# Two graph-attention layers on one chip: masks and queries of the first layer in halves, and a new order of the work between the layers and at the end

## The chip, the cores and the metric

One Trainium2 chip, eight cores. Each core computes one of the eight batch elements with the same program; no core waits for another. The time is the device time in microseconds (us) of the slowest core, as the median over several executions.

## The reference, cut to what matters

```python
# x (8, 1024, 128), adj (1024, 1024) of 0/1, shared by all batch elements; 4 heads of 32
def layer0(x):                       # per batch element
    q, k, v = x @ Wq.T + bq, x @ Wk.T + bk, x @ Wv.T + bv      # split in 4 heads
    s = clip(q @ k.T / sqrt(32), -10, 10)                      # 1024 x 1024 per head
    s = where(adj_chunked == 0, -10, s)
    out = (per-chunk softmax over 128 keys, @ v, summed over the 8 chunks) @ Wo.T + bo + x
    return (out - mean) * rsqrt(var + 1e-5) * gamma + beta     # first norm
def layer1(x):
    q, k, v = ...                                              # as above, other weights
    s = where(adj == 0, -inf, q @ k.T / sqrt(32))
    return softmax(s over 1024 keys) @ v @ wo.T + bo
x = layernorm(x + layer0(x))                                   # second norm
x = layernorm(x + layer1(x))
```

## The kernel before, in words

Everything is written by hand, engine by engine, with semaphores: the order of the code of an engine is the order in which it runs, and each instruction that waits holds back all that stands behind it on its engine. 128 tokens are a tile, T = 8 tiles.

**Layer 0** keeps the scores transposed (keys on the partitions, queries along the row). Its 8 query tiles form four blocks (`BLOCKS`: 4, 2, 1 and 1 tiles), and a block is worked off in steps of 512 query columns: 16 steps (`STEPS`), the first eight on block 0. Step s makes 4 heads x 512 scores on TensorE (`score0`, L433), clipped and masked on VectorE in two units of 1024 (`clip`, L722), exponentiated on ScalarE (`exp0`, L972). TensorE then sums over the keys with a matrix of ones (`sums`, L449) and multiplies by the values (`mix0`, L468); ScalarE takes the inverse of the sums as a logarithm (`log_sums`, L978) and an exponential (`inverse_sums`, L982); VectorE multiplies by it (`scale`, L731, for step s - 2 behind the clips of step s), and GpSimd adds the steps of a block (`add`, L1129, `fold`, L1156). TensorE's order is: scores of step s + 1, a projection if one is due, mix of s - 1, sums of s. Projections share PSUM banks by the table `FILLS` (name, bank, engine that takes the result out). The masks are 0/1 integers in DRAM; those of the first two key tiles come as integers into `adj_int` over SyncE's queue and are turned into clip masks by VectorE (L702), the others come over GpSimd's queue, cast to bf16, and are turned in place (L707).

**The norm of a block** (`project_out0`, L393): residual, mean and variance (`take_stats`, L744, `take_moments`, L750), 1/sqrt on ScalarE as logarithm and exponential (`deviation`, L1033 and L1035), then gamma and beta, then a second mean and variance, a second deviation, and the normalised x1. For blocks 0 and 1 the elementwise part lies on GpSimd (`affine`, L1139 to L1145, and `normalise0`, L1152), one tile after the other with two column operands; for blocks 2 and 3 it lies on VectorE (`off_mean`, L766, `affine`, L773, `normalise0`, L789). `NORM_ORDER` lists the norms in the order in which they are done.

**Between the layers** TensorE transposes x1 (`turn_x1`, L380, "T1.n"), ScalarE copies it out (L987), TensorE projects keys and queries of layer 1 (`project1`, L371, "K1.n", "Q1.n"; values, L367, "V1.n"), ScalarE takes them out (L992, L999). SyncE copies the queries to other partitions by DMA (`q_moved`), so that four heads of scores run side by side. The first query tile's scores come in two halves: `half_scores` (L484) needs tiles 0 to 3 of x1, `other_half_scores` (L492) all of it; VectorE masks them and finds the row maxima (L796, L803).

**Layer 1** has 32 units (8 query tiles x 4 heads) in 16 pairs p: scores (`score1`, L509), mask and row maximum on VectorE (`mask_max`, L813), exponential on ScalarE (L1010), 8 transposes per unit on TensorE (`turn`, L527), copied out by VectorE (L825) or ScalarE (L1020) through three rotating banks (`SLOTS`), product with the values (`mix1`, L547). For each group of tiles (`GROUPS`: 2, 2, 2, 1, 1) the inverse sums are spread by GpSimd, transposed (`turn_inverse`, L563), multiplied in by VectorE (`norm_context`, L842), projected (`project_out1`, L571), given the residual (L849) and normalised.

Two waits of the code that the steps below speak of:

```python
def score0(s):                                  # TensorE
    if s:
        pe.wait_ge(l0_clipped, 2 * s - 1)
def second_stats(part):                         # VectorE
    if part < 2:
        dve.wait_ge(pool_affined[part], 3)
```

## Time and profile before

| | us |
|---|---|
| median of 3 runs (168.55 to 171.72) | 168.97 |
| the profiled execution | 169.53 |
| its span, slowest core (core 5) | 167.7 |
| spans of the eight cores | 164.1 to 167.7 |
| TensorE busy | 147.4 (88%) |
| VectorE busy | 128.6 (77%) |
| ScalarE busy | 118.7 (71%) |
| GpSimd busy | 51.4 (31%) |

The profiled execution took 169.53 us, of which the span from the first to the last instruction of the slowest core is 167.7 us and 1.8 us lie around it. PE is TensorE, PEld its weight load, DVE VectorE, ACT ScalarE, POOL GpSimd, SP SyncE. In the timeline and the waits, "[0.53 <-PE psum L433]" says that the engine had been idle for 0.53 us and that TensorE's instruction of line 433 ended the wait. PEclk is the clock that TensorE was granted, as a share of 2.4 GHz: 1.00 is 2.4 GHz, 0.50 is 1.2 GHz.

### The profile page before, as it was taken

Reading aid. Unit: us, or ns where it says so; the run is one execution under the profiler, and the core shown is the slowest. Engines: PE = TensorE matmul, PEld = TensorE weight load, DVE = VectorE, ACT = ScalarE, POOL = GpSimd, SP = SyncE. Lnnn points to the kernel's source line nnn. Section 1 sums busy time; section 2 is a strip of 40 time slices with the busy share of each in tenths; the row PEclk is TensorE's granted clock in tenths of the full one; section 3 lists DMA queues with packets and bytes.
Section 4 is the critical chain, followed back from the end, with each engine's and each line's share of the span. In section 5 each row is a group of like instructions: output and inputs, shape, how many; then the busy total and the mean of one; then the engine's idle time right before and its main releaser. Section 6 shows DMA issues by size and latency. Waiting matters only on the chain. (4 is left out here: it accounts for less than half of the span.)

```text
span 167.7 us, 4190 instructions; the slowest of 8 cores (164.1 to 167.7 us)
## 1 busy us (share of the span) xinstructions
PE 147.4 (88%) x1660; PEld 84.8 (51%) x1660; DVE 128.6 (77%) x247; ACT 118.7 (71%) x209; POOL 51.4 (31%) x64
## 2 busy tenths in 40 slices
PE   7857899999999747993878989999999999999890
PEld 2431232233356326572332776767767677676660
DVE  1359697999999948667154899977989798979743
ACT  3266898899987947666132877888969986998522
POOL 7600035664553894995700000010002100210020
PEclk9999999999999995699555799999999999999997
DMA  4999980999300000000001000020000100010002
GB/s 138 235 148 127 255 149 0 150 140 157 62 4 0 4 0 4 0 2 8 8 7 44 2 0 4 0 63 4 2 4 0 35 0 4 2 35 0 0 4 62
DMA packets 8323, 7.80 MB, mean 47 GB/s; under 512 B 2416, under 2 KB 6512, under 8 KB 8304
## 3 DMA queue, kind: packets, MB, share of 16 engines
q0 software_dynamic: 4976, 3.93, 18.4%
q1 hardware_dynamic: 3328, 3.61, 7.7%
q8 instruction: 13, 0.21, 0.6%
q14 instruction: 6, 0.05, 0.1%
HBM read 10.42 MB, written 0.52 MB: 65 GB/s over the span
## 5 line engine op out<-in xcount | busy, mean ns | idle before, releaser
L722 DVE SCALAR_TENSOR_TENSOR stage<-psum,clip_mask 128x1024 f32<-128x1024 f32 x32 | 37.8, 1216 | 4.0 <-issue 2.0
L972 ACT ACTIVATE ring<-stage 128x1024 f32<-128x1024 f32 x32 | 33.7, 1053 | 10.1 <-DVE stage L722 10.1
L1010 ACT ACTIVATE stage<-stage,row_max 128x1024 f32<-128x1024 f32 x32 | 36.5, 1149 | 3.6 <-DVE row_max L803 3.0
L813 DVE CUSTOM_DVE_ANT_0 stage<-psum,bias_mask 128x1024 f32<-128x1024 f32 x28 | 33.2, 1221 | 5.4 <-issue 4.4
L527 PEld LDWEIGHTS psum<-ident,stage 128*128 128x128 f32 x256 | 28.2, 143 | 12.4 <-ACT stage L1010 9.1
L527 PE MATMUL psum<-ident,stage 128*128 128x128 f32 x256 | 32.9, 282 | 0.0
L1020 ACT ACTIVATE ring<-psum 128x512 f32<-128x512 f32 x34 | 18.4, 596 | 10.8 <-PE psum L527 10.8
L433 PE MATMUL psum<-q,k 32*128 32x128 f32 (+2 forms) x256 | 19.3, 420 | 4.9 <-DVE stage L722 4.6
L1129 POOL TENSOR_TENSOR context_sum<-context_sum,scaled 128x512 f32<-128x512 f32 x11 | 14.1, 1283 | 29.3 <-DVE scaled L731 29.1
L1166 POOL TENSOR_TENSOR spread_inv<-inv_sum,ones 128x256 f32<-128x256 f32 (+1 forms) x5 | 2.6, 527 | 65.0 <-DVE inv_sum L832 65.0
L825 DVE COPY ring<-psum 128x512 f32<-128x512 f32 x30 | 19.6, 685 | 1.7 <-PE psum L527 1.7
L468 PE MATMUL psum<-ring,v_tok 128*32 128x128 f32 (+2 forms) x256 | 18.0, 403 | 2.4 <-DVE scaled L731 1.5
L433 PEld LDWEIGHTS psum<-q,k 32*128 32x128 f32 x256 | 10.2, 202 | 18.3 <-DVE stage L722 16.5
L449 PE MATMUL psum<-ring,ones 128*32 128x512 f32 x128 | 17.7, 625 | 1.2 <-ACT v_tok L966 0.8
L547 PE MATMUL psum<-ring,v_tok 128*32 128x128 f32 x512 | 17.3, 276 | 0.0
L509 PE MATMUL psum<-k,q 32*128 32x512 f32 x56 | 16.7, 675 | 0.3 <-DMA q_moved<-q 0.2
L509 PE MATMUL psum<-k,q_moved 32*128 32x512 f32 x56 | 16.7, 675 | 0.0
L547 PEld LDWEIGHTS psum<-ring,v_tok 128*32 128x32 f32 x512 | 13.0, 109 | 3.0 <-ACT ring L1020 1.8
L978 ACT ACTIVATE inverse<-psum 128x512 f32<-128x512 f32 x16 | 9.4, 587 | 4.2 <-PE psum L449 4.1
L468 PEld LDWEIGHTS psum<-ring,v_tok 128*32 128x32 f32 x256 | 6.7, 116 | 9.1 <-DVE scaled L731 4.1
L731 DVE TENSOR_TENSOR scaled<-psum,inverse 128x512 f32<-128x512 f32 x13 | 8.9, 683 | 1.6 <-PE psum L468 1.6
L982 ACT ACTIVATE inverse<-inverse 128x512 f32<-128x512 f32 x16 | 9.9, 620 | 0.0
(104 smaller groups left out, 164.6 us busy)
## 6 DMA issues: line engine op xcount, KB each, us to landing
bias_mask<-adj POOLq DMA_DIRECT2D x1, 2048.0 KB, 16.9
clip_mask<-adj_t POOLq DMA_DIRECT2D x5, 256.0 KB, 12.9
c_in<-pack_c SPq DMA_DIRECT2D x1, 640.0 KB, 8.1
adj_int<-adj_t SPq DMA_DIRECT2D x1, 512.0 KB, 5.9
clip_mask<-adj_t POOLq DMA_DIRECT2D x1, 512.0 KB, 14.0
x_tok<-x SPq DMA_DIRECT2D x1, 512.0 KB, 11.4
b_in<-pack_b SPq DMA_DIRECT2D x1, 448.0 KB, 8.0
a_in<-pack_a SPq DMA_DIRECT2D x1, 386.5 KB, 3.0
```

The costliest lines, as they stand in the source:

```text
L433: mm = pe.matmul(pair_banks(2 * s + h // 2)[:, h % 2, at:at + width(s)], k0[rows, kt * P:(kt + 1) * P], q0[rows, queries(s)], start=True, ...
L449: mm = pe.matmul(bank(sum_bank(s))[HD * h:HD * (h + 1), :], ones[:, :], ring[:, 2 * (s % RING) + h // 2, h % 2 * HALF:(h % 2 + 1) * HALF], ...
L468: mm = pe.matmul(bank(mix_bank(s))[HD * h:HD * (h + 1), at:at + width(s)], v_tok[0][:, kt, HD * h:HD * (h + 1)], ring[:, 2 * (s % RING) + ...
L509: mm = pe.matmul(bank(2 * i + moved), q1[moved][rows, cols], k1[rows, moved * HALF:(moved + 1) * HALF], start=True, stop=True)
L527: mm = pe.transpose(slot_bank(f"T{u}.{c}")[:, t * P:(t + 1) * P], stage[:, u % STAGE, (4 * c + t) * P:(4 * c + t + 1) * P], ident[:, :])
L547: mm = pe.matmul(target[HD * h:HD * (h + 1), qt % 4 * P:(qt % 4 + 1) * P], v_tok[1][:, kt, HD * h:HD * (h + 1)], ring[:, (HEADS * qt + h) ...
L722: dve.scalar_tensor_tensor(out=stage[:, u % STAGE, :].rearrange("p (h n) -> p h n", h=2), in0=pair_banks(u), scalar=0.5, in1=mask_of(s)[:, ...
L813: dve.tensor_tensor_reduce(out=stage[:, u % STAGE, :], in0=psum[:, 2 * (u % 2):2 * (u % 2) + 2, :].rearrange("p b n -> p (b n)"), in1=bias ...
L825: dve.tensor_copy(ring[:, u % TURNED, c * HALF:(c + 1) * HALF], slot_bank(name)).then_inc(copied["dve"], 1)
L972: act.activation(ring[:, u % (2 * RING), :], stage[:, u % STAGE, :], ACT.Exp, scale=EXP_SCALE0).then_inc(l0_exped, 1)
L1010: act.activation(stage[:, u % STAGE, :], stage[:, u % STAGE, :], ACT.Exp, bias=row_max[:, u:u + 1], scale=-1.0, accum_out=row_sum[:, u:u + ...
L1020: act.activation(ring[:, u % TURNED, c * HALF:(c + 1) * HALF], slot_bank(name), ACT.Copy).then_inc(copied["act"], 1)
```

## The change

The parts that the diff shows, in the order of time:

- The integer masks of the first two key tiles come in two transfers with a semaphore each, and VectorE turns them in two instructions, the second one behind the first two clips. The first four query tiles are projected in two pieces of 256 columns and taken out in two pieces.
- The projection of the second half of the keys (K0.1) stands one step earlier on TensorE, and VectorE takes it out instead of ScalarE.
- GpSimd's `affine` and `normalise0` work with tensor-tensor instructions over a whole block (mean and deviation spread along the row), and only the one that multiplies by the deviation waits for it. One `fold` goes; TensorE's projection of block 3 adds two pieces instead.
- `deviation(1)`, the second bias mask, and the order of everything between the layers are moved; the transposes of x1 go behind the projection of block 2, T1.1 and T1.2 behind `half_scores`, the values V1.0 ahead of `other_half_scores`.
- At the end R3 (transposed inverse sums of tile 6) goes behind mix(6,1), O3 ahead of R4, VectorE's last copies behind the norm of group 3's context; the last tile's residual is added by TensorE, and its statistics and its normalisation read PSUM.

```diff
 FILLS = (
-    [("K0.first", 6, "act"), ("Q0.0", 7, "dve"), ("K0.rest", 4, "act"), ("V0.0", 6, "act"), ("K0.1", 7, "act"),
+    [("K0.first", 6, "act"), ("Q0.0", 7, "dve"), ("Q0.half", 5, "dve"), ("K0.rest", 4, "act"), ("V0.0", 6, "act"), ("K0.1", 7, "dve"),
...
-            sp.dma_start(adj_int[:, :, :], adj_t_view[:, 0:2, 0:HALF]).then_inc(first_adj_loaded, DMA)
+            for kt in range(2):
+                sp.dma_start(adj_int[:, kt, :], adj_t_view[:, kt, 0:HALF]).then_inc(first_adj_loaded[kt], DMA)
...
+                    for part, start in ((name, 0), ("Q0.half", 2 * P)):
+                        pe.matmul(bank_of(part)[:, 0:2 * P], w_t["Q0"], x_t[0][:, start:start + 2 * P], start=True, stop=True)\
+                          .then_inc(filled, 1)
...
@@ VectorE, the steps of layer 0 @@
                     clip(2 * s + 1)
+                    if s == 0:
+                        make_first_clip_mask(1)
...
+                if s == 1:
+                    take_keys0("K0.1", (4, 8))
...
+                if s == 16:
+                    make_bias_masks(2, 4)
...
@@ ScalarE, the steps of layer 0 @@
-                if s == 12:
-                    deviation(0)
+                if s in (12, 14):
+                    deviation(s // 2 - 6)
...
@@ GpSimd @@
             def affine(part):
                 n, (t0, t1) = 2 * part, tiles(part)
+                at, done = y[:, t0:t1, :], pool_affined[part]
                 pool.wait_ge(moments_made, moments_by(n))
+                pool.tensor_tensor(at, at, spread_tokens(moments[:, n, 0:t1 - t0, 0], t1 - t0), ALU.subtract).then_inc(done, 1)
+                pool.wait_ge(done, 1)
+                pool.tensor_tensor(at, at, spread(row_of(GAMMA), t1 - t0), ALU.mult).then_inc(done, 1)
                 pool.wait_ge(rstd_made, moments_by(n))
-                for t in range(t0, t1):
-                    last = pool.tensor_scalar(y[:, t, :], y[:, t, :], moments[:, n, t - t0, 0:1], rstd[:, n, t - t0:t - t0 + 1],
-                                              ALU.subtract, ALU.mult)
...
+                pool.wait_ge(done, 2)
+                pool.tensor_tensor(at, at, spread_tokens(rstd[:, n, 0:t1 - t0], t1 - t0), ALU.mult).then_inc(done, 1)
+                pool.wait_ge(done, 3)
+                pool.tensor_tensor(at, at, x_beta[:, t0:t1, :], ALU.add).then_inc(done, 1)
...
             def normalise0(part):
+                pool.tensor_tensor(at, at, spread_tokens(moments[:, n, 0:t1 - t0, 0], t1 - t0), ALU.subtract).then_inc(done, 1)
                 pool.wait_ge(rstd_made, moments_by(n))
...
+                pool.tensor_tensor(x_tok[:, t0:t1, :], at, spread_tokens(rstd[:, n, 0:t1 - t0], t1 - t0), ALU.mult)\
+                    .then_inc(x1_made[part], 1)
...
-            fold(scaled[:, (STEPS - 2) % SCALED, :], P, 5)
...
@@ ScalarE, behind the last step @@
+            deviation(4)
             take_turned_x1(0)
-            deviation(4)
+            deviation(5)
+            deviation(3)
             deviation(6)
             take_keys1("K1.0")
             take_queries1("Q1.0")
-            deviation(3)
-            deviation(5)
             deviation(7)
+            take_queries1("Q1.1")
...
@@ VectorE, the end @@
             add_residual1(2)
-            copy_turned(UNITS - 2, 0)
             invert(4)
+            group_stats(2)
+            norm_context(3)
+            copy_turned(UNITS - 2, 0)
             copy_turned(UNITS - 1, 0)
-            norm_context(3)
-            group_stats(2)
             add_residual1(3)
+            group_stats(3)
             norm_context(4)
-            group_stats(3)
-            add_residual1(4)
+            normalise1(3)
             group_stats(4)
-            normalise1(3)
             normalise1(4)
```

How the instructions stand on two engines, before and after. Line numbers of the second piece are those of the changed file: L380 there is L371 before (a projection of layer 1), L389 is L380 (a transpose of x1), L411 to L421 are L402 to L411 (the output projections of blocks 2 and 3).

TensorE before, from the transposes of block 0's x1 (T1.0) to K1.1 and Q1.1, which one row holds:

```order
L380 MATMUL psum<-ident,x_tok 128x128 x4
L468 MATMUL psum<-ring,v_tok 32x128 x16
L402 MATMUL psum<-x_bo,ident 128x128
L405 MATMUL psum<-b_in,context_sum 128x128
L402 MATMUL psum<-x_bo,ident 128x128
L408 MATMUL psum<-b_in,scaled 128x128
L411 MATMUL psum<-b_in,scaled 128x128 x4
L371 MATMUL psum<-x_t,c_in 128x512
L371 MATMUL psum<-x_t,c_in 128x128
L380 MATMUL psum<-ident,x_tok 128x128 x3
L484 MATMUL psum<-k,q 128x512 x4
L371 MATMUL psum<-x_t,c_in 128x384 x2
```

TensorE in the changed kernel, the same place (K1.0, Q1.0, first half of the scores, Q1.1, T1.1 and T1.2, K1.1, T1.3, K1.2, V1.0, second half):

```order
L389 MATMUL psum<-ident,x_tok 128x128 x4
L411 MATMUL psum<-x_bo,ident 128x128
L418 MATMUL psum<-b_in,scaled 128x128 x2
L421 MATMUL psum<-b_in,scaled 128x128 x4
L380 MATMUL psum<-x_t,c_in 128x512
L380 MATMUL psum<-x_t,c_in 128x128
L494 MATMUL psum<-k,q 128x512 x4
L380 MATMUL psum<-x_t,c_in 128x384
L389 MATMUL psum<-ident,x_tok 128x128 x3
L380 MATMUL psum<-x_t,c_in 128x384
L389 MATMUL psum<-ident,x_tok 128x128
L380 MATMUL psum<-x_t,c_in 128x128
```

The scores (L484, then L494) no longer stand behind T1.1 and T1.2 but ahead of them, Q1.1 comes ahead of K1.1, and T1.0 stands behind the last mix and the projection of block 2. Behind the last row shown of before come T1.3, K1.2 and L492, the second half of the scores; behind the last row shown the changed kernel has L376 (V1.0), then L502, the second half of the scores.

TensorE before, from the projection O2 to the last one:

```order
L571 MATMUL psum<-c_in,normed 128x128 x2
L563 MATMUL psum<-ident,spread_inv 128x128
L547 MATMUL psum<-ring,v_tok 32x128 x16
L527 MATMUL psum<-ident,stage 128x128 x16
L547 MATMUL psum<-ring,v_tok 32x128 x16
L563 MATMUL psum<-ident,spread_inv 128x128
L547 MATMUL psum<-ring,v_tok 32x128 x16
L571 MATMUL psum<-c_in,normed 128x128
L547 MATMUL psum<-ring,v_tok 32x128 x16
L571 MATMUL psum<-c_in,normed 128x128
```

TensorE in the changed kernel, the same place (L587 is a projection, L558 a mix, L574 a transpose of the inverse sums, L538 the transposes of a pair, L584 the residual of the last tile):

```order
L587 MATMUL psum<-c_in,normed 128x128 x2
L558 MATMUL psum<-ring,v_tok 32x128 x32
L574 MATMUL psum<-ident,spread_inv 128x128
L538 MATMUL psum<-ident,stage 128x128 x16
L587 MATMUL psum<-c_in,normed 128x128
L574 MATMUL psum<-ident,spread_inv 128x128
L558 MATMUL psum<-ring,v_tok 32x128 x32
L584 MATMUL psum<-x_bo,ident 128x128
L587 MATMUL psum<-c_in,normed 128x128
```

The transpose R3 stood directly behind O2; now two mixes stand between them, and the last transposes of a pair come behind it.

## Rows read from the trace of the kernel before

**Rows 1.** The page, part 2, the span of the slowest core in 40 equal slices
```profile
PE   7857899999999747993878989999999999999890
...
PEclk9999999999999995699555799999999999999997
```

**Rows 2.** Spans and mean granted clock of the cores
```profile
core 5: 167.7 us, clock 0.933
...
die 1 (median of its cores): 164.6 us, clock 0.973
```

**Rows 3.** Timeline of core 5, the start: start, length, what, idle time before
```profile
8.36 2.36 DVE L722 SCALAR_TENSOR_TENSOR stage<-psum,clip_mask 128x1024 f32<-128x1024 f32 x2 [0.53 <-PE psum L433]
...
12.50 0.43 DVE L707 TENSOR_SCALAR clip_mask<-clip_mask 128x1024 bf16<-128x1024 bf16 x1 [1.79 <-DMA clip_mask<-adj_t]
...
17.21 1.06 PE L468 MATMUL psum<-ring,v_tok 128*32 128x512 f32 x8 [0.90 <-ACT k L960]
...
20.30 2.36 DVE L722 SCALAR_TENSOR_TENSOR stage<-psum,clip_mask 128x1024 f32<-128x1024 f32 x2 [1.26 <-PE psum L433]
```

**Rows 4.** Timeline of core 5, GpSimd and who waits for it, steps 12 to 14
```profile
55.25 3.46 POOL L1139 TENSOR_SCALAR y<-y,moments,rstd 128x128 f32<-128x128 f32 x4 [2.63 <-ACT rstd L1035]
...
58.79 1.29 POOL L1143 TENSOR_TENSOR y<-y,c_in 128x512 f32<-128x512 f32 x1
...
61.46 0.87 DVE L744 BATCH_NORM_STATS2 stats<-y 128x6 f32<-128x128 f32 x4 [2.37 <-POOL y L1145]
...
63.91 2.09 PE L433 MATMUL psum<-q,k 32*128 32x128 f32 x32 [2.83 <-DVE stage L722]
```

**Rows 5.** The page, part 5: groups, busy us and mean ns of one, idle before
```profile
L972 ACT ACTIVATE ring<-stage 128x1024 f32<-128x1024 f32 x32 | 33.7, 1053 | 10.1 <-DVE stage L722 10.1
...
L978 ACT ACTIVATE inverse<-psum 128x512 f32<-128x512 f32 x16 | 9.4, 587 | 4.2 <-PE psum L449 4.1
...
L982 ACT ACTIVATE inverse<-inverse 128x512 f32<-128x512 f32 x16 | 9.9, 620 | 0.0
```

**Rows 6.** Timeline of core 5, the last steps of layer 0
```profile
70.62 0.42 DVE L738 TENSOR_TENSOR y<-psum,x_bo 128x256 f32<-128x256 f32 x1 [1.57 <-PE psum L393]
...
74.04 0.69 DVE L731 TENSOR_TENSOR scaled<-psum,inverse 128x512 f32<-128x512 f32 x1 [1.56 <-PE psum L468]
```

**Rows 7.** Timeline of core 5, between the layers
```profile
76.98 0.67 ACT L992 ACTIVATE k<-psum,a_in 128x512 f32<-128x512 f32 x1
...
78.90 1.61 POOL L1152 TENSOR_SCALAR x_tok<-y,moments,rstd 128x128 f32<-128x128 f32 x2 [1.55 <-ACT rstd L1035]
...
79.88 0.30 PE L380 MATMUL psum<-ident,x_tok 128*128 128x128 f32 x1 [2.84 <-POOL x_tok L1152]
...
90.39 0.75 DVE L803 CUSTOM_DVE_ANT_0 stage<-psum,bias_mask,half_max 128x512 f32<-128x512 f32 x1 [4.40 <-PE psum L492]
```

**Rows 8.** Windows of 2 us (start, length, busy, PEclk, DMA): core 1, then core 5
```profile
84.00:86.00 2.00, 1.02 (x5) 0.38 (x3) 1.27 (x6) 1.36 (x4) 0.00 (x0) 1.00 0.00 0
...
84.00:86.00 2.00, 2.00 (x5) 0.90 (x3) 1.98 (x8) 0.58 (x1) 0.00 (x0) 0.50 0.00 0
```

**Rows 9.** Timeline of core 5, the first masks of layer 1
```profile
96.13 0.69 DVE L691 TENSOR_TENSOR v_tok<-psum,c_in 128x512 f32<-128x512 f32 x1
...
100.87 0.69 DVE L712 TENSOR_SCALAR bias_mask<-bias_mask 128x2048 bf16<-128x2048 bf16 x1
```

**Rows 10.** The chain that ended last, in order of time: start, length, what
```profile
103.89 1.14 PE psum L509 x8
...
154.28 0.62 PE psum L571 x4
...
155.76 0.30 PE psum L563
...
162.88 0.30 DVE normed L842
...
163.82 0.30 DVE y L849
```

More of the change, by code:

```diff
@@ L109, in turn_slots @@
         for g, (_, end) in enumerate(GROUPS):
-            if p == 2 * end + 1:
+            if p == 2 * end + 1 and g < 3:
                 slots.append((f"R{g}", "act"))
@@ L345, in project_queries0 @@
                 bank_free(name)
-                pe.matmul(bank_of(name), w_t["Q0"], x_t[half], start=True, stop=True).then_inc(filled, 1)
+                if half:
+                    pe.matmul(bank_of(name), w_t["Q0"], x_t[1], start=True, stop=True).then_inc(filled, 1)
+                else:
+                    for part, start in ((name, 0), ("Q0.half", 2 * P)):
+                        pe.matmul(bank_of(part)[:, 0:2 * P], w_t["Q0"], x_t[0][:, start:start + 2 * P], start=True, stop=True)\
+                          .then_inc(filled, 1)
             def project_values0(half):
@@ L406, in project_last_out0 @@
                 else:
-                    pe.wait_ge(l0_folded, 5)
-                    pe.matmul(target, scaled[:, (STEPS - 2) % SCALED, 0:P], w_t["O0"], start=False, stop=False)
+                    pe.wait_ge(l0_folded, 4)
+                    for k in range(2):
+                        pe.matmul(target, scaled[:, (STEPS - 2) % SCALED, k * P:(k + 1) * P], w_t["O0"], start=False, stop=False)
                     pe.wait_ge(l0_scaled, STEPS)
@@ L567, in project_out1 @@
                 name = f"O{g}"
+                slot_free(name)
+                last = GROUPS[g][1] == T
+                if last:
+                    pe.wait_ge(x1_biased, 2)
+                    pe.matmul(slot_bank(name)[:, 0:P], ident[:, :], x_bo[:, T - 1, :], start=True, stop=False)
                 pe.wait_ge(l1_normed, g + 1)
-                slot_free(name)
                 for i in range(GROUPS[g][1] - GROUPS[g][0]):
                     mm = pe.matmul(slot_bank(name)[:, i * P:(i + 1) * P], normed1[:, g % 2, i * P:(i + 1) * P], w_t["O1"],
-                                   start=True, stop=True)
+                                   start=not last, stop=True)
                 mm.then_inc(l1_turned, 1)
@@ L581, in _ @@
             fill("Q0.0")
+            fill("Q0.half")
             project_queries0(0)
@@ L617, in _ @@
                     project_out0(1)
+            mix0(STEPS - 1)
+            fill("O0.2")
+            project_last_out0(2)
             pe.wait_ge(l0_logged, STEPS - 1)
@@ L631, in _ @@
             project1("Q1.0")
+            half_scores()
+            fill("Q1.1")
+            project1("Q1.1")
+            pe.wait_ge(l0_scaled, STEPS - 1)
             fill("T1.1")
@@ L636, in _ @@
             turn_x1(2)
-            half_scores()
             taken_from("T1.2")
@@ L648, in _ @@
             project1("K1.2")
+            fill("V1.0")
+            project1("V1.0")
             other_half_scores()
@@ L651, in _ @@
             turn(0)
-            fill("V1.0")
-            project1("V1.0")
             turn(1)
@@ L665, in _ @@
                 for g, (_, end) in enumerate(GROUPS):
-                    if p == 2 * end + 1:
+                    if p == 2 * end + 1 and g < 3:
                         turn_inverse(g)
@@ L682, in take_queries0, with take_keys0 @@
             def take_queries0(half):
-                name = f"Q0.{half}"
+                parts = [("Q0.1", 0, HALF)] if half else [("Q0.0", 0, 2 * P), ("Q0.half", 2 * P, HALF)]
+                for name, start, end in parts:
+                    dve.wait_ge(filled, filled_by(name))
+                    dve.tensor_scalar(q0[:, half * HALF + start:half * HALF + end], bank_of(name)[:, 0:end - start], b_col["Q0"], Q0_SCALE,
+                                      ALU.add, ALU.mult).then_inc(taken["dve"], 1)
+            def take_keys0(name, k_tiles):
                 dve.wait_ge(filled, filled_by(name))
-                dve.tensor_scalar(q0[:, half * HALF:(half + 1) * HALF], bank_of(name), b_col["Q0"], Q0_SCALE, ALU.add, ALU.mult)\
-                   .then_inc(taken["dve"], 1)
+                dve.tensor_scalar(k0[:, k_tiles[0] * P:k_tiles[1] * P], bank_of(name)[:, 0:(k_tiles[1] - k_tiles[0]) * P],
+                                  b_col["K0"], None, ALU.add).then_inc(taken["dve"], 1)
             def take_values1(name):
@@ L1089, in _ @@
                 for g, (_, end) in enumerate(GROUPS):
-                    if p == 2 * end + 1:
+                    if p == 2 * end + 1 and g < 3:
                         take_inverse(g)
@@ L1093, in _ @@
                         deviation(2 * PARTS + g)
+            take_inverse(3)
+            deviation(2 * PARTS + 2)
             copy_turned(UNITS - 2, 1)
@@ L1096, in _ @@
             take_inverse(4)
-            deviation(2 * PARTS + 2)
             deviation(2 * PARTS + 3)
```

86 lines of the change are left out of this document (38 added, 48 removed), and 8 rows, old and new, of the table FILLS.

## The prediction

> **What bounds the kernel now.** I read the page's slices first, then the cores, then the timeline of the slowest core from front to back at every wait, then the chain of waits. In the slices the reader is to see three kinds of stretch [rows 1]: TensorE nearly full and at 2.4 GHz in the last two fifths, thinner in layer 0, and two places (slices 16 and 17, and 20 to 23, counted from one) where PEclk is 5 to 7. In the chain [rows 10] everything from 103.89 us on is TensorE work without a gap up to 154.90: layer 1 is TensorE's, and nothing of the change shortens that stretch. Time can come from four places only: the start, the hole behind step 12, the passage between the layers, and the tail. The slowest core is core 5, 3.1 us behind the median of its die [rows 2]; the windows say why: at 84 us it still ran at 1.2 GHz, core 1 at 2.4 again [rows 8]. All times below are core 5's; the sum is made against this execution, 169.53 us (span 167.7), which is 0.56 above the median of the runs shown. A measurement of this kernel can tell about 2% from no change.
>
> **The start.** The first clip waits for scores, these for the queries [rows 3]. In halves the queries are ready some 0.2 us earlier. That is lost again: behind two clips VectorE waits until 12.50 for the next mask by DMA, and still will, since the same bytes are under way. One more transfer of SyncE puts b_in off by one issue, about 0.4 us, which V0.0 can bear. What stays is K0.1. Now mix(0) starts at 17.21 because ScalarE takes K0.1 just before it. In the changed order TensorE projects it at about 11.9, and VectorE takes it behind the fourth clip (12.84 + 2.35 = 15.2) for some 0.75, the price of a 512-column copy with a bias. So mix(0) runs 16.0 to 17.1, sums 17.1 to 18.15, scores of step 3 18.15 to 19.3. VectorE: two clips 15.95 to 18.3, a mask 0.42, the scaling 0.69, next clip at 19.4, where it stood at 20.30 with a wait of 1.26: **-0.9**. Bounds: 0 (the mask's DMA lands 0.9 later because the queue holds one more transfer) and -1.26 (the whole wait). I take the walk's 0.9.
>
> **The hole behind step 12.** GpSimd takes 3.46 us for four tiles with two column operands, then 1.29 and about as much again for gamma and beta; VectorE waits 2.37 for it, TensorE 2.83 behind VectorE [rows 4]. The new form is four tensor-tensor instructions of 512 columns. At 1.29 each that is 5.2 us against 6.2, and the first two no longer wait for the deviation, which came 2.6 us after GpSimd was free. They end 3.6 us earlier, 1.3 before VectorE asks: **-2.35**. Bounds: if the two instructions with a spread operand cost double, the chain is 2.6 longer, 1.3 past its cover, and -1.05 is left; at three times it is 0, the low end; the high end is -2.37.
> The Trainium skill ("GPSIMD Engine Reference", Engine selection) says that two-input elementwise work is about 2x slower there than on VectorE while one-input work is roughly line-rate. By that rule swapping the one-input form for two two-input ones would lengthen the chain; the row disagrees, 0.87 per tile for the first against 0.32 for the second.
>
> **Steps 14 and 15.** Let t be the start of step 14's first clip, 62.67 before, 60.3 less the start's gain after. Before, TensorE had slept 2.83 and ran the next four groups at 1.2 GHz (the scores of step 15 took 2.09); VectorE then waited 1.57 for the projection O0.1 and ScalarE for the sums, and the last scaling began at 74.04 = t + 11.4 [rows 6]. With TensorE awake these waits go, and ScalarE is next: from the first exponential at t + 1.3, four exponentials of 1.05, three logarithms of 0.59, three inverses of 0.62 and two deviations of 0.5 are 8.8 [rows 5]; with 0.2 for the wait for the last sums the last inverse ends at t + 10.3. The scaling is at t + 10.35: **-1.05**. deviation(1), now ahead of step 14's second exponential, costs 0.5 of it. Bounds: 0 and -2.0 (no ScalarE limit).
>
> **Between the layers.** From the last scaling, 74.04, to the second half of the masks, 90.39, is 16.35 us before [rows 7]. After, from t + 10.35 on: O0.2, T1.0 and O0.3 keep TensorE until t + 13.2 (14 passes of 0.11 behind T1.0), K1.0 and Q1.0 until t + 14.5. GpSimd folds once and runs four instructions of 256 columns, at 0.65 to 0.72: done at t + 12.9. VectorE does second_stats(1) to t + 13.8, block 3's statistics to 14.3; ScalarE has three deviations before it takes K1.0 at t + 15.0, Q1.0 by 16.0. (Before it took K1.0 at 76.98, t + 14.3: this step is later than it was.) Then half_scores 16.1 to 17.25, Q1.1 to 18.1, T1.1 and T1.2 to 18.75, ScalarE's copy, K1.1 19.5 to 20.35, T1.3, its copy, K1.2 by 21.6, V1.0 1.05, second half 1.15, so VectorE's second half starts at t + 23.9. Before: t + 27.7, because T1.1 waited 2.84 for GpSimd's second normalisation and held back the scores, and all that followed ran at 1.2 GHz. From the last scaling that is 13.55 against 16.35: **-2.8**. V1.0's copy, 0.69, moved into this stretch, lies in VectorE's wait there. Cover: the moved queries land 2 to 4 us after Q1.1 is taken, before their use at t + 24. Bounds: -1.0 (half of the passage at 1.2 GHz) and -4.4 (all of VectorE's wait).
>
> **First units of layer 1.** From the second half of the masks to the point where TensorE has no more gaps, VectorE sets the time: its instructions there are back to back. V1.0 and the second bias mask, 0.69 each, leave it [rows 9]: **-1.3**, from 13.5 to 12.2. Bounds: 0 (ScalarE's exponentials are nearly as full) and -1.38.
>
> **The tail.** TensorE's chain stopped 0.86 us for a free bank before R3 (154.90 to 155.76) [rows 10]. The two mixes now fill it. Then every bank's copy comes one step sooner than asked, except T31.1, which waits for VectorE's copy of T30.0 (about 0.1), and the last mix ends 0.8 earlier. Its residual sum, 0.30 and a handoff, is replaced by a matmul that lies ahead of the wait; statistics read PSUM directly: another 0.3. **-1.05**. Bounds: -0.3 (the order of banks gives the 0.86 back elsewhere) and -1.35.
>
> **Sum.** -0.9 - 2.35 - 1.05 - 2.8 - 1.3 - 1.05 = -9.45, from 169.53: 160.1 us.
>
> **Rivals.**
> A, a sleeping TensorE. The walk has no idle stretch of TensorE over 1.5 us between the layers where before there was one of 2.84, but several short ones. In the trace core 5 fell to 1.2 GHz at about 80 and stayed there until about 94 [rows 1, 8]. If one core does so for 4 us in this stretch, where TensorE's queue sets the time, 2 us are lost: 162.1; if one has core 5's 3.1 us [rows 2] besides, up to 165.2. Against it: through layer 0, with gaps under 1 us, PEclk stays 9. The slowest of eight counts, so one such core is enough. The Trainium skill ("TensorE: Matmul & The Clock Gate", HAM oscillation) says that idle gaps bring the clock down and activity brings it back; by that rule alone the short gaps would cost nothing and 160.1 stands, and rows 4 and 7 agree as far as they go, the fall coming behind idle stretches of 2.83 and 2.84.
> B, GpSimd moves onto the path. second_stats(1), which waits for it, now stands ahead of block 3's statistics on VectorE, and its deviation ahead of K1.0 and Q1.0 on ScalarE. Each us that GpSimd is late goes into the passage whole. With 0.4 more on each of four instructions it is 1.6: 161.7.
> C, the gains stay in their holes. If a new wait takes the place of step 12's and the passage keeps its length, only start, first units and tail are left, 3.25: 166.3.
> D, slower than before: more gaps keep TensorE at 1.2 GHz beyond the passage into layer 1, where it is full for 51 us [rows 10]. Each us at 1.2 GHz there costs 0.5. The gain of 9.45 is gone from 19 us on; with 22 us the time is 171. Core 5's longest stretch was 14 us and ended before that stage. Against it: full work brought the clock back every time.
>
> **How the numbers follow.** Forecast 160.1 with 0.55; A 0.28, B 0.10, C 0.05, D 0.02. Low end 158.8: the tail, the hole and the start at their better bounds (0.7) and part of the passage's. High end 164.6: A with most of its second part; beyond it lie the rest of A, C and D. Faster by over 2% (under 165.6) are the forecast, A and B: 0.93; C 0.05; D 0.02.
>
> **What would show it.** Right: no wait for GpSimd ahead of second_stats(0); scores of step 15 in about 1.2 us; VectorE's second half of masks near 83.3 (90.39 less 7.1); the gapless stretch from about 95.5 (103.89 less 8.4); 2.4 GHz from 60 to 94 on all cores; no pause behind O2. Wrong: a clip at 20.3 as before, a PEclk of 0.5 between the layers, ScalarE or VectorE waiting for GpSimd ahead of K1.0.

## The result, and the profile after

| | before | after |
|---|---|---|
| median, us | 168.76 (168.19 to 171.72) | 161.41 (161.09 to 161.68) |
| ratio, 95% interval | | 0.957 (0.953 to 0.961) |
| profiled execution | 169.53 | 161.2 |
| its span, slowest core | 167.7 (core 5) | 159.3 (core 0) |
| spans of the cores | 164.1 to 167.7 | 156.0 to 159.3 |

The kernel is faster by 4.3%; 160.1 was forecast, in a range from 158.8 to 164.6. The number came out close, but the term of the passage between the layers missed by 2.0 us and the others by about 0.5 to 0.8, and rival A, a sleeping TensorE, is there on seven of the eight cores. A ratio uses only the executions in which neither die ran slower as a whole; the ranges of times hold all of them.

The cores, span and mean granted clock, to be held against [rows 2]:

```profile
core 0: 159.3 us, clock 0.973
core 1: 158.5 us, clock 0.973
core 2: 159.0 us, clock 0.976
core 3: 156.0 us, clock 0.999
```

Core 3 is the one to look at: it ran the same program 3.3 us faster. The page's slices of core 0 show the two things that the change did between the layers, to be held against [rows 1]:

```profile
PE   6957999999999787994967899999999999999990
...
PEclk9999999999999999999569999999999999999997
```

The low clock that stood in slices 16 and 17, behind the hole of step 12, is gone. Of the four low slices 20 to 23 two are left, a 5 and a 6 in slices 20 and 21.

The timeline of core 0 (start, length, what, idle time before), at the places of [rows 3] and [rows 4]:

```profile
12.76 1.16 PE L359 MATMUL psum<-b_in,a_in 128*128 128x128 f32 x8 [1.37 <-DMA b_in<-pack_b]
...
16.77 1.07 PE L478 MATMUL psum<-ring,v_tok 128*32 128x512 f32 x8
...
20.15 1.21 DVE L747 SCALAR_TENSOR_TENSOR stage<-psum,clip_mask 128x1024 f32<-128x1024 f32 x1
...
53.66 1.28 POOL L1169 TENSOR_TENSOR y<-y,c_in 128x512 f32<-128x512 f32 x1
54.57 0.66 DVE L732 TENSOR_SCALAR clip_mask<-clip_mask 128x1024 bf16<-128x1024 bf16 x1
55.11 1.04 POOL L1172 TENSOR_TENSOR y<-y,rstd 128x512 f32<-128x512 f32 x1 [0.17 <-ACT rstd L1067]
...
55.75 0.95 DVE L737 TENSOR_SCALAR bias_mask<-bias_mask 128x2048 bf16<-128x2048 bf16 x1
...
59.48 0.86 DVE L769 BATCH_NORM_STATS2 stats<-y 128x6 f32<-128x128 f32 x4
...
61.91 1.17 PE L443 MATMUL psum<-q,k 32*128 32x128 f32 x32 [0.36 <-DVE stage L747]
```

The wait for GpSimd (2.37) is gone from L769, TensorE's wait ahead of the scores of step 15 fell from 2.83 to 0.36, and they run at 2.4 GHz (1.17 where 2.09 stood). The start is another picture: the first value projection (L359) waits for `b_in`, which it did not do before, and the first clip of step 3, which stood at 20.30, stands at 20.15.

The end of layer 0 and the passage, for [rows 6] and [rows 7], core 0:

```profile
70.23 0.69 DVE L756 TENSOR_TENSOR scaled<-psum,inverse 128x512 f32<-128x512 f32 x1 [0.53 <-PE psum L478]
...
72.62 0.73 POOL L1174 TENSOR_TENSOR y<-y,x_beta 128x256 f32<-128x256 f32 x1
...
73.38 0.49 DVE L769 BATCH_NORM_STATS2 stats<-y 128x6 f32<-128x128 f32 x2
...
75.04 0.67 ACT L1024 ACTIVATE k<-psum,a_in 128x512 f32<-128x512 f32 x1
...
76.02 2.09 PE L494 MATMUL psum<-k,q 32*128 32x512 f32 x8 [2.16 <-ACT q L1031]
...
85.80 0.75 DVE L828 CUSTOM_DVE_ANT_0 stage<-psum,bias_mask,half_max 128x512 f32<-128x512 f32 x1 [0.41 <-PE psum L502]
```

and the same two instructions on core 3:

```profile
75.06 1.14 PE L494 MATMUL psum<-k,q 32*128 32x512 f32 x8 [2.16 <-ACT q L1031]
...
82.43 0.75 DVE L828 CUSTOM_DVE_ANT_0 stage<-psum,bias_mask,half_max 128x512 f32<-128x512 f32 x1 [0.41 <-PE psum L502]
```

Both wait the same 2.16 us for ScalarE's copy of the first queries. On core 0 the half scores then take 2.09 and the second half of the masks starts 9.78 us after them; on core 3 it is 1.14 and 7.37. A window of 2 us (start, length, busy of PE, PEld, DVE, ACT, POOL, PEclk, DMA) says it in one number, core 0 first, then core 3, as in [rows 8]:

```profile
76.00:78.00 2.00, 1.98 (x8) 0.51 (x8) 0.66 (x3) 0.50 (x2) 1.39 (x2) 0.50 0.07 16
```

```profile
76.00:78.00 2.00, 1.37 (x9) 0.69 (x5) 1.94 (x6) 0.92 (x3) 1.27 (x1) 1.00 0.16 33
```

The end, in the chain of core 0, for [rows 10]:

```profile
97.57 1.07 PE psum L520 x8
...
147.78 0.56 PE psum L587 x4
...
154.83 0.42 PE psum L584 x2
155.25 0.50 PE psum L587 x2
...
155.77 0.31 DVE stats L769
...
156.95 0.41 DVE y L891
```

The tail, from the end of O2 to the end of the last normalisation, was 10.79 us (154.90 to 165.69) and is 9.04 (148.32 to 157.36), on every core within a few hundredths.

### The profile page after: what moved, and what is told of

Its sections match the earlier page's. It is cut to its first block, busy times and chain, and to the rows that moved or that the text cites. A ratio compares the mean times of both kernels' runs of the same rounds, so it can differ in the third digit from the quotient of the medians.

```text
span 159.3 us, 4202 instructions; the slowest of 8 cores (156.0 to 159.3 us)
## 1 busy us (share of the span) xinstructions
PE 142.5 (89%) x1666; PEld 83.2 (52%) x1666; DVE 130.4 (82%) x249; ACT 117.5 (74%) x208; POOL 48.7 (31%) x59
## 3 DMA queue, kind: packets, MB, share of 16 engines
q0 software_dynamic: 4976, 3.93, 19.1%
## 4 chain that ended last, share of the span: by engine, by line
PE 62%; DVE 11%; ACT 11%; DMA 7%; issue 6%; POOL 1%; SPq 1%; DVEq 0%; ACTq 0%
PE psum L538 17%; PE psum L558 9%; PE psum L520 9%; DMA b_in<-pack_b 7%; PE psum L459 7%; PE psum L478 5%; PE psum L443 5%; DVE stage L747 4%; ACT stage L1042 3%; ACT ring L1004 3%; PE psum L380 2%; DVE scaled L756 2%; PE psum L587 1%; ACT inverse L1010 1%; PE psum L359 1%
## 5 line engine op out<-in xcount | busy, mean ns | idle before, releaser
L538 PEld LDWEIGHTS psum<-ident,stage 128*128 128x128 f32 x256 | 27.5, 141 | 14.0 <-ACT stage L1042 9.1
L538 PE MATMUL psum<-ident,stage 128*128 128x128 f32 x256 | 32.8, 278 | 1.6 <-ACT stage L1042 1.2
L443 PE MATMUL psum<-q,k 32*128 32x128 f32 (+2 forms) x256 | 18.4, 401 | 1.8 <-DVE stage L747 1.8
L478 PE MATMUL psum<-ring,v_tok 128*32 128x128 f32 (+2 forms) x256 | 17.1, 385 | 2.9 <-DVE scaled L756 1.8
L850 DVE COPY ring<-psum 128x512 f32<-128x512 f32 x30 | 19.5, 683 | 0.0
L459 PE MATMUL psum<-ring,ones 128*32 128x512 f32 x128 | 16.8, 596 | 0.7 <-DVE y L763 0.2
L443 PEld LDWEIGHTS psum<-q,k 32*128 32x128 f32 x256 | 9.3, 184 | 15.3 <-DVE stage L747 13.7
L558 PE MATMUL psum<-ring,v_tok 128*32 128x128 f32 x512 | 16.9, 275 | 0.0
L520 PE MATMUL psum<-k,q 32*128 32x512 f32 x56 | 15.8, 638 | 0.0
L520 PE MATMUL psum<-k,q_moved 32*128 32x512 f32 x56 | 15.8, 639 | 0.0
L558 PEld LDWEIGHTS psum<-ring,v_tok 128*32 128x32 f32 x512 | 13.1, 109 | 2.8 <-ACT ring L1052 1.8
## 6 DMA issues: line engine op xcount, KB each, us to landing
b_in<-pack_b SPq DMA_DIRECT2D x1, 448.0 KB, 10.6
```

The costliest lines, as they stand in the source:

```text
L443: mm = pe.matmul(pair_banks(2 * s + h // 2)[:, h % 2, at:at + width(s)], k0[rows, kt * P:(kt + 1) * P], q0[rows, queries(s)], start=True, ...
L459: mm = pe.matmul(bank(sum_bank(s))[HD * h:HD * (h + 1), :], ones[:, :], ring[:, 2 * (s % RING) + h // 2, h % 2 * HALF:(h % 2 + 1) * HALF], ...
L478: mm = pe.matmul(bank(mix_bank(s))[HD * h:HD * (h + 1), at:at + width(s)], v_tok[0][:, kt, HD * h:HD * (h + 1)], ring[:, 2 * (s % RING) + ...
L520: mm = pe.matmul(bank(2 * i + moved), q1[moved][rows, cols], k1[rows, moved * HALF:(moved + 1) * HALF], start=True, stop=True)
L538: mm = pe.transpose(slot_bank(f"T{u}.{c}")[:, t * P:(t + 1) * P], stage[:, u % STAGE, (4 * c + t) * P:(4 * c + t + 1) * P], ident[:, :])
L558: mm = pe.matmul(target[HD * h:HD * (h + 1), qt % 4 * P:(qt % 4 + 1) * P], v_tok[1][:, kt, HD * h:HD * (h + 1)], ring[:, (HEADS * qt + h) ...
```

## The experiments

Each run was timed against the kernel before on the same chip; ratios are to it. The first four runs shared one chip, the next four another, the last four a third, so times of different groups are less alike than ratios or lengths in the traces. Theory 1 is in all of them the reading of the two traces above.

**The passage's clock.** Eight matmuls of zeros into a bank that is free stand in TensorE's wait ahead of the half scores:

```diff
             project1("Q1.0")
+            pe.wait_ge(l0_logged, STEPS)
+            for _ in range(8):
+                pe.matmul(bank(7), zeros[:, 0:P], zeros[:, :], start=True, stop=True)
             half_scores()
```

> The changed kernel with eight matmuls of zeros (bf16, 128 x 512, result never read) on TensorE between Q1.0 and the first half of layer 1's scores, where it idled 2.16 us on core 0. Theory 1 (the passage lost its last 2 us because that idle stretch brings the clock to 1.2 GHz on six of eight cores): PEclk stays at or near 1.00 between the layers on most cores, first half scores take 1.15 us instead of 2.09, VectorE's second half of masks starts about 2.5 us earlier on core 0's kind of core, and the time falls from 161.4 by 1.5 to 2.5 us. Theory 2 (the clock is not what limits the passage, ScalarE's and VectorE's queue is): the clock is repaired but the time moves by less than 0.5 us. If the fillers end late they cost up to 0.5 us.

160.23 us, ratio 0.943 (0.937 to 0.950). Core 0 in its timeline (of the eight matmuls seven are in this row):

```profile
72.93 1.67 PE L650 MATMUL psum<-zeros 128*128 128x512 bf16 x7
...
75.03 1.14 PE L494 MATMUL psum<-k,q 32*128 32x512 f32 x8 [0.43 <-ACT q L1034]
```

The half scores ran in 1.14 on all eight cores, and the second half of the masks came 7.36 to 7.38 us after them, where without the filler only core 3 had that. Core 0's masks, at 82.41, owe 2.4 us of their gain to this and 1.0 to an earlier start. The idle stretch of 2.16 is what brought the clock down. By the ratios, 0.943 against 0.957, the filler is worth about 2.3 us, by the medians on two chips 1.2. Where the span stayed long (cores 2, 4 and 5: 158.8, 157.6 and 157.7, the others 155.4 to 156.0), the clock was low at the start instead.

**The start's transfer.** `b_in` is issued between the two mask transfers:

```diff
-            for kt in range(2):
-                sp.dma_start(adj_int[:, kt, :], ...).then_inc(first_adj_loaded[kt], DMA)
-            sp.dma_start(b_in[:, :], pack_b).then_inc(b_loaded, DMA)
+            sp.dma_start(adj_int[:, 0, :], ...).then_inc(first_adj_loaded[0], DMA)
+            sp.dma_start(b_in[:, :], pack_b).then_inc(b_loaded, DMA)
+            sp.dma_start(adj_int[:, 1, :], ...).then_inc(first_adj_loaded[1], DMA)
```

> The changed kernel with b_in sent ahead of the second mask transfer on SyncE's queue. Theory 1 (the start lost its 0.9 us because one more transfer ahead of b_in makes it land at 10.6 us after issue instead of 7.6, and TensorE waits 1.1 to 1.6 us for it in front of the values and of K0.1): b_in lands 1 to 2 us earlier, the wait for it falls below 0.5 us, step 3's first clip comes about 0.8 us earlier, and the time falls by 0.5 to 1.0 us. Theory 2 (the queues share the same engines, and what lands first only changes places): b_in lands earlier, but the second integer mask or the first cast mask lands later by as much, and the time stays within 0.3 us.

160.62 us (158.9 to 161.15), ratio 0.943 (0.935 to 0.950). The DMA issues of core 0 (KB, us from issue to landing), the changed kernel first, then this one:

```profile
b_in<-pack_b SPq DMA_DIRECT2D x1, 448.0 KB, 10.6
```

```profile
b_in<-pack_b SPq DMA_DIRECT2D x1, 448.0 KB, 7.3
```

No core waits for `b_in` any more, V0.0 takes 1.16 on all of them, and the first clip of step 3, at 19.1 to 20.8 in the changed kernel, stands at 17.8 to 18.7. Theory 2 has a part in it: five cores now wait 0.45 to 1.62 us for the second integer mask. That costs less than `b_in` did.

**GpSimd's form.** The four tiles with two column operands come back in `affine`, and with them the wait for the deviation ahead of all four instructions (not shown in this cut); all else as changed:

```diff
-                pool.tensor_tensor(at, at, spread_tokens(moments...), ALU.subtract)
-                pool.tensor_tensor(at, at, spread(row_of(GAMMA), ...), ALU.mult)
-                pool.tensor_tensor(at, at, spread_tokens(rstd...), ALU.mult)
+                for t in range(t0, t1):
+                    last = pool.tensor_scalar(y[:, t, :], y[:, t, :], moments..., rstd..., ALU.subtract, ALU.mult)
+                pool.tensor_tensor(at, at, spread(row_of(GAMMA), ...), ALU.mult)
```

> The changed kernel with GpSimd's affine in its old form (one instruction per tile with mean and deviation as column operands, both waited for first); normalise0 keeps the new form. Theory 1 (the new form is what closes the hole behind step 12): VectorE waits some 2 us for it again in front of the second statistics of block 0, TensorE falls to 1.2 GHz there, and block 1's chain is 0.3 to 0.6 us longer on the path, since its second statistics now stand in front of ScalarE's copy of the keys: 3 to 4.5 us slower, 164.4 to 166. Theory 2 (the moved order would have hidden most of it): under 1.5 us slower.

164.22 us, ratio 0.968 (0.963 to 0.974), against 0.957 of the changed kernel in its own comparison. The timeline of its slowest core:

```profile
56.97 0.42 DVE L732 TENSOR_SCALAR clip_mask<-clip_mask 128x1024 bf16<-128x1024 bf16 x1
57.62 3.45 POOL L1169 TENSOR_SCALAR y<-y,moments,rstd 128x128 f32<-128x128 f32 x4 [2.64 <-ACT rstd L1067]
57.90 0.70 DVE L737 TENSOR_SCALAR bias_mask<-bias_mask 128x2048 bf16<-128x2048 bf16 x1
...
63.83 0.87 DVE L769 BATCH_NORM_STATS2 stats<-y 128x6 f32<-128x128 f32 x4 [2.36 <-POOL y L1175]
```

The wait of 2.36 is back. On core 0 the stretch from the first clip of step 3 to the scores of step 15 is 43.59 before, 41.76 after and 43.72 here, so the whole gain of the hole, 1.8 to 2.0, is this edit: the form and the later wait for the deviation together, which no run parts. The two masks at 0.42 and 0.70 explain why it is not 2.37 (below). What follows is longer too: from the scores of step 15 to the half scores core 0 has 15.37 against 14.11, nearly all of it in steps 14 and 15, where the clock fell behind the wait. The run lies between the two theories, 2.8 us slower by the medians and 1.9 by the ratios.

**The whole start as before** (one mask transfer, queries in one piece, K0.1 a step later on ScalarE):

> The changed kernel with the whole start as before: one transfer for the two integer masks (still turned in two instructions), queries in one piece, K0.1 projected a step later and taken by ScalarE. Theory 1 (the start's edits as they stand bring nothing on the slowest cores, because what K0.1's move gives is lost to the late b_in): within 0.4 us of the changed kernel. Theory 2 (they bring the 0.9 us of the forecast, and the missing time is all in the passage): 0.7 to 1.1 us slower.

163.09 us, but between 159.36 and 164.82 and without a usable ratio: inconclusive as a time. Its trace shows what the cut of the transfer does. `b_in` on core 0, with the same 512 KB ahead of it in one transfer:

```profile
b_in<-pack_b SPq DMA_DIRECT2D x1, 448.0 KB, 8.3
```

Over the eight cores it takes 7.3 to 8.0 us in the kernel before and 7.4 to 9.3 here, with one transfer ahead, against 9.2 to 10.6 in the changed kernel, with two. No core waits for it here.

**The changed kernel again**, beside the next three:

> The changed kernel itself again, as the reference for the three others on this chip. Both theories: 161 to 162.5 us, ratio to the kernel before 0.952 to 0.962, PEclk of 0.5 between the layers on most cores.

163.22 us (162.1 to 164.51), ratio 0.969 (0.953 to 0.985), slower than both theories had it. Its slowest core, 162.3, lost at two places what cores 1 and 2, at clock 0.999 and 1.000, did not (155.8 and 155.5). At the start V0.0 waited 1.95 for `b_in` and then took 2.07, and step 3's clip came at 22.08 where core 1 has 19.00. In the passage the half scores still ran in 1.14 behind the idle stretch of 2.17, but the clock fell right behind them, and the second half of the masks came 10.81 after them instead of 7.37. So the changed kernel's time depends on how many of its cores lose the clock, and where.

**Both repairs together**, the filler and `b_in` first:

> The changed kernel with both repairs: b_in ahead of the second mask transfer, and eight zero matmuls in TensorE's idle stretch in front of the first half scores. Theory 1 (the late b_in and the 1.2 GHz stretch are the two causes of the missing time, one after the other, and add up): all cores between 154.8 and 156.2 us of span, clock 1.00, time 157.0 to 158.0, 3.5 to 4.5 us under the changed kernel. Theory 2 (one hides the other): not below 159.2.

157.45 us (157.18 to 157.94), ratio 0.931 (0.921 to 0.942), better than either kernel. Its cores:

```profile
core 0: 155.4 us, clock 0.995
...
core 2: 154.8 us, clock 1.000
...
core 5: 154.5 us, clock 1.000
core 6: 156.2 us, clock 0.995
```

**The old order of half scores and transposes** (T1.1 and T1.2 ahead of the half scores, Q1.1 behind K1.1):

```diff
             project1("Q1.0")
-            half_scores()
-            fill("Q1.1")
-            project1("Q1.1")
...
             turn_x1(2)
+            half_scores()
...
             project1("K1.1")
+            fill("Q1.1")
+            project1("Q1.1")
```

> The changed kernel with the old order in the passage on TensorE: T1.1 and T1.2 ahead of the first half scores, Q1.1 behind K1.1 (ScalarE's copies in the same order). Theory 1 (the new place of the scores fills TensorE's wait for GpSimd's second normalisation, but the chain of keys goes on behind it at the same pace): the first half scores come 0.5 to 1 us later, the second half of the masks within 1 us of the changed kernel, time 0 to 1 us slower. Theory 2 (this move is what the passage gained): 2 to 3 us slower.

160.37 us, ratio 0.950 (0.940 to 0.960), where the run beside it of the changed order had 0.969 (0.953 to 0.985). Both theories missed. Core 0:

```profile
74.79 0.65 PE L389 MATMUL psum<-ident,x_tok 128*128 128x128 f32 x3 [1.94 <-POOL x_tok L1183]
75.37 2.09 PE L494 MATMUL psum<-k,q 32*128 32x512 f32 x8
...
82.82 0.75 DVE L828 CUSTOM_DVE_ANT_0 stage<-psum,bias_mask,half_max 128x512 f32<-128x512 f32 x1 [0.41 <-PE psum L502]
```

GpSimd is now early enough, so the transposes fill part of ScalarE's time. On core 0 the second half of the masks comes 7.45 us after the half scores although these ran at 1.2 GHz, against 9.78 in the changed order. Two cores kept their clock; core 6:

```profile
75.17 1.14 PE L494 MATMUL psum<-k,q 32*128 32x512 f32 x8
...
81.24 0.75 DVE L828 CUSTOM_DVE_ANT_0 stage<-psum,bias_mask,half_max 128x512 f32<-128x512 f32 x1 [0.41 <-PE psum L502]
```

From the last scaling to the second half of the masks these two have 12.09 us, where every core of the changed order that kept its clock has 13.2. So the passage was not gained by putting the half scores first: that move costs 1.07 us of it.

**`b_in` first, K0.1 back** on ScalarE a step later:

```diff
-("K0.1", 7, "dve")
+("K0.1", 7, "act")
@@ VectorE @@
-                if s == 1:
-                    take_keys0("K0.1", (4, 8))
@@ ScalarE @@
+                if s == 1:
+                    take_keys0("K0.1", (4, 8))
```

> b_in ahead of the second mask transfer, as in the run before with that edit, but K0.1 projected a step later and taken by ScalarE as in the kernel before. Theory 1 (once b_in is in time, K0.1's move is worth the 0.9 us of the forecast or more): step 3's first clip at 19.4 to 20.3 us instead of 18.5, 0.8 to 1.6 us slower than with b_in first alone. Theory 2 (the gain of that run came from b_in and the clock alone): within 0.3 us of it.

161.46 us, ratio 0.953 (0.940 to 0.966). The clip of step 3 is at 19.5 to 20.6 again instead of 17.8 to 18.7, by the medians of the cores 1.1 us. That is the worth of K0.1, once `b_in` is in time.

The last four undo one part each on top of both repairs, so that the clock stays out of it.

**The second bias mask back** in layer 1's first units, from step 16:

> The kernel with both repairs, but layer 1's second bias mask turned on VectorE behind its fourth pair of copies, as in the kernel before, instead of behind layer 0's step 14. Theory 1 (in layer 1's first units VectorE sets the time, in layer 0's last steps ScalarE does): from the second half of the masks to the scores of pair 4, 0.7 us more, nothing gained ahead of it, 0.5 to 0.7 us slower than both repairs' 157.45. Theory 2 (ScalarE's exponentials are as late there): under 0.2 us.

158.17 us, ratio 0.933 (0.927 to 0.939). Pair 4's scores start 12.29 us after the second half of the masks instead of 11.70, on every core: 0.59. But the passage ahead of it is 0.32 shorter, also on every core (12.83 against 13.15 from the last scaling on), which theory 1 did not have. Behind layer 0's step 14 the mask runs beside GpSimd's `fold`, which takes 1.06 there and 0.73 in this run, and the half scores start the same 2.67 us after GpSimd's last `affine` instruction in both. The move is worth 0.27 net.

**The tail's order as before**, with the residual left on TensorE (TensorE's part is shown; VectorE's and ScalarE's orders go back with it):

```diff
-            mix1(T - 2, 1)
-            turn_inverse(3)
             turn(UNITS - 2)
             turn(UNITS - 1)
-            project_out1(3)
+            mix1(T - 2, 1)
             turn_inverse(4)
             mix1(T - 1, 0)
+            project_out1(3)
```

> The kernel with both repairs, but the tail's order as before on all engines (R3 directly behind O2, mix(6,1) behind the last transposes, R4 ahead of O3, VectorE's last copies ahead of the norm of group 3); the last residual stays on TensorE. Theory 1 (TensorE's stop of 0.86 us in front of R3 is what the order repairs): the stop is back, from the end of O2 to the end of the last normalisation 0.8 to 1.3 us more, 0.8 to 1.3 us slower. Theory 2 (the residual is the larger part): under 0.5 us.

159.83 us, ratio 0.943 (0.936 to 0.950). The tail is 11.28 against 9.04, 2.24 more where 0.8 to 1.3 was expected, of which 1.48 lies ahead of the end of the last mix and 0.76 behind it. The first part is the term: before had 7.93 there, the changed kernel 6.50, this one 7.98. TensorE's stop ahead of R3 is back with 0.94; where the other 0.5 lies was not taken apart. The second part probably belongs to the mixture of old order and new residual, since before itself had only 0.32 more there.

**The last residual back** on VectorE:

> The kernel with both repairs, but the last tile's residual added by VectorE and its statistics read from SBUF, as before. Theory 1: one instruction of 0.30 us and one handoff back in the last chain, 0.3 to 0.4 us slower by the trace from the end of the last mix, at the edge of what the times show. Theory 2 (reading PSUM for the statistics costs what it saves): within 0.1 us in the trace.

158.13 us, ratio 0.933 (0.928 to 0.939); the tail 9.57 against 9.04, all of it behind the last mix.

**The first queries in one piece:**

> The kernel with both repairs, but the first four query tiles projected and taken in one piece, as before. Theory 1 (the wait for the first cast mask swallows what the halves give): first clip 0.1 to 0.3 us later on cores with the same early matmul times, third clip at the same time wherever VectorE waits for the mask, time within 0.3 us. Theory 2 (the halves count): 0.3 us slower or more.

157.46 us, ratio 0.929 (0.924 to 0.935), against 157.45 with halves on another chip. Step 3's clip at 18.0 to 18.9, with halves at 17.7 to 19.5: the halves do nothing that is seen.

## Why the prediction was right or wrong

The terms against this profile, core 5 before and core 0 after:

| term | forecast | measured | from | median of the eight cores |
|---|---|---|---|---|
| start | -0.9 | -0.15 | 20.30 to 20.15 | 20.01 to 20.26 |
| hole behind step 12 | -2.35 | -1.85 | 42.37 to 40.52 | 42.36 to 40.52 |
| steps 14 and 15 | -1.05 | -1.81 | 11.37 to 9.56 | 10.29 to 9.57 |
| between the layers | -2.8 | -0.78 | 16.35 to 15.57 | 15.27 to 14.73 |
| first units | -1.3 | -1.80 | 13.50 to 11.70 | 12.88 to 11.70 |
| full stretch | 0 | -0.19 | 51.01 to 50.82 | 50.99 to 50.81 |
| tail | -1.05 | -1.75 | 10.79 to 9.04 | 10.79 to 9.04 |
| behind the last instruction | 0 | -0.1 | 2.03 to 1.94 | |

That is -8.4, the difference of the spans, 167.7 to 159.3. The forecast had -9.45. The median of the spans fell by 6.0 only, 164.75 to 158.7: core 5 stood 3.0 behind the median before, much of it by its low clock, and core 0 stands 0.6 behind it now.

Two of the prediction's own signs of being wrong came: a clip of step 3 at 20.2 to 20.8 on five cores, and a PEclk of 0.5 between the layers. Its signs for the hole came as it said.

**Start, wrong.** The failed step is "One more transfer of SyncE puts b_in off by one issue, about 0.4 us, which V0.0 can bear." `b_in` lands 9.2 to 10.6 us after its issue instead of 7.3 to 8.0. The bytes ahead of it are the same, and with them in one transfer again it takes 7.4 to 9.3, so the cut is the cause; how it delays what stands behind it is not shown. TensorE waits 0.4 to 1.6 us for it, and on four cores the two projections behind it then run at 1.2 GHz. With `b_in` in time the clip comes at 18.5 on the median core, a gain of 1.5 where 0.9 was forecast, and K0.1 is 1.1 of it. Queries in halves: nothing, as the walk had it. The Trainium skill ("DMA: Bandwidth & Descriptors", Rules for kernel authors) says to coalesce many small transfers into one large one. This case's traces agree, though 256 KB is not small: cut in two, the mask put `b_in` off by about 2 us. Putting `b_in` between the two pieces, where only 256 KB stand ahead of it, gave 5.6 to 7.7 us.

**Hole, right in its mechanism, 0.5 too large.** The spread operands cost no more than a plain row (1.06 and 1.04 of 512 columns, gamma 1.28), so the bound of doubled cost fell away. What was left out is that GpSimd now works while VectorE turns its masks: these take 0.66 and 0.95 instead of 0.42 and 0.70, which is the 0.5.

**Steps 14 and 15, sized too small on core 5.** The median core gained 0.72 only; the other 1.1 of core 5's 1.81 us is its clock, at 1.2 GHz until about 70 us in the kernel before, where core 1 was back at 66. What the walk had wrong is the length after the change, 10.35 where all eight cores have 9.56 to 9.58. It added mean durations of ScalarE to 8.8. The instructions of a queue overlap: the next begins some 0.1 us before the length given for the one ahead is over. From the first of these exponentials to the last inverse is 8.3 where the walk, with its wait, had 9.0.

**Between the layers, the likeliest case did not come on most of the cores.** The walk holds on core 3, which kept its clock: from the last scaling to the second half of the masks 13.2 us, 13.55 forecast. It failed in "The walk has no idle stretch of TensorE over 1.5 us": the one ahead of the half scores is 2.16, and behind it the clock fell, rival A with its own place. The walk itself had 1.6 there, from t + 14.5 to 16.1; TensorE came 1.3 earlier than it said and ScalarE's copy 0.7. The fall costs core 0 2.4 us, inside what A had, 2 to 5.1. With the start's loss of 1.0 this is the whole difference between cores 0 and 3. The Trainium skill ("TensorE: Matmul & The Clock Gate", HAM oscillation) says that idle gaps bring the clock down. The trace agrees in the cause, as the filler shows, and the same gap of 2.16 left core 3 at 2.4 GHz. A second step of this walk failed as well: it credited the gain to the scores no longer standing behind T1.1, and the run with the old order shows that this move costs 1.07 at full clock. What did shorten the passage was not taken apart; GpSimd's new form in `normalise0` and the moved deviations are the candidates.

**First units, right on the median core.** 13.5 was core 5 with its low clock; the median of the eight cores before is 12.88. Against this, 11.70 is 1.18 less, half of it the bias mask (0.59); the rest is put down to V1.0, which no run moved back. The other 0.6 of the 1.80 is the clock that core 5 had lost. The mask's 0.59 is not all gain, since it costs 0.32 where it now stands.

**Tail, right in both parts, the first too small.** The order was put at about 0.8 and is worth 1.43 ahead of the last mix; residual and statistics were put at 0.3 and brought 0.32 behind it, 0.52 by the experiment that undoes them.

**Rivals.** B, GpSimd on the path: there, but small. VectorE's second statistics of block 1 start at 73.38, 0.03 after GpSimd's last `affine` instruction has ended and 0.15 after VectorE's own instruction before, and the run with the bias mask back shows that 0.32 us less on GpSimd brings the half scores 0.32 sooner. C: not seen. D: not seen, the clock came back within the passage; the full stretch kept its length.

So 160.1 and 161.4 lie close by luck: against core 5, start, hole and passage brought 3.3 us less than forecast, and steps 14 and 15, first units and tail 2.0 more, of which some 1.7 is core 5's lost clock and not the change. With `b_in` in time and the filler in the wait, the version with both repairs has 157.5 us.

## What to carry to other kernels

Before a transfer is cut in pieces, list what stands behind it in the same queue, and put what TensorE needs next ahead of the piece that has time. When a hole is closed, look for the longest idle stretch that is left on TensorE, since the slowest of eight cores pays for it; matmuls of zeros there cost nothing here (the half scores start 5.78 us after the last scaling with them and 5.79 without). Undo a reordering by itself once the wait that it was made for is gone: here it had become a loss. Compare stages on the median core too, since the slowest core before and the slowest after lose their clock at different places. Time undone parts one at a time on a version whose clock is steady: there 0.5 us is seen in every core, while the changed kernel itself moved between 161.4 and 163.2 from one chip to the next.

## What the runs showed of the hardware

- The same idle stretch is not the same on every core: 2.16 us brought the clock down on seven cores and left core 3 at 2.4 GHz; in the second run of the changed kernel one core ran the half scores at full clock behind it (1.14) and fell to 1.2 GHz only then, for some 10 us; at the start a wait of 1.11 and one of 1.37 left it (cores 3 and 0), 1.05 and 1.27 did not (cores 6 and 7). Where the limit lies stays open.
- GpSimd and VectorE slow each other: VectorE's in-place masks went from 0.42 to 0.66 and from 0.70 to 0.95 while tensor-tensor instructions ran on GpSimd, and GpSimd's `fold` of 256 columns from 0.73 to 1.06 beside a mask. Beside GpSimd's instructions with two column operands the mask kept its 0.70 (55.53 in the kernel before).
- On GpSimd the tensor-tensor form takes 1.04 to 1.29 for 512 columns (1.61 once, beside a mask), with an operand spread from one column per tile or not, against 3.45 for the four tiles with two column operands.
- A transfer of 448 KB lands 7.3 to 8.0 us after its issue behind one transfer of 512 KB in the same queue (7.4 to 9.3 in a second run), 9.2 to 10.6 behind two of 256 KB (8.7 to 10.1 in four further runs), and 5.6 to 7.7 behind one of 256 KB: cutting the transfer costs far more than one more issue, 0.45.
